# Three engines' orders of work within a turn laid out anew in a fused attention and quantised-linear kernel

### What is the reference?

```python
q = elu(ln(x) @ Wq.T + bq) + 1;  k = elu(ln(x) @ Wk.T + bk) + 1;  v = ln(x) @ Wv.T + bv   # 16 heads of 32
S_t = sum over s <= t of outer(k_s, v_s);  z_t = sum over s <= t of k_s    # per head: causal linear attention
o   = (q_t @ S_t) / max(q_t . z_t, 1e-6)
x1  = x + ln(o @ Wo.T + bo)
xq  = quantise(ln(x1)); wq = quantise(weight)     # FP6 E2M3 grid, one scale for each block of 32
out = x1 + ln(xq @ wq.T + bias)
```

### What was edited?

The order of the calls in the turns of ScalarE, VectorE and GpSimd is laid out anew. The calls are the same, and so are the functions that they call, with their waits. TensorE's and the DMA queue's programs are as before. The hunks stand in this order: ScalarE, VectorE (two), GpSimd.

```diff
@@ -672,73 +672,76 @@
 
                 if prev:
                     o_norm(i - 1, 2)
+                xd_hi(0)
+                if first:
+                    high("q")
+                    high("o")
                 k(0)
                 if first:
-                    high("q")
-                xd_hi(0)
+                    high("v")
                 if prev:
                     r_norm(i - 1, 2)
+                k(1)
+                k(2)
+                if prev:
                     o_norm(i - 1, 3)
-                k(1)
-                if first:
-                    high("o")
-                k(2)
+                k(3)
+                xd_hi(1)
+                if first:
+                    wf_high(0)
                 if prev:
                     r_norm(i - 1, 3)
-                k(3)
-                if first:
-                    high("v")
-                xd_hi(1)
-                f_norm(0)
+                if first:
+                    wf_high(1)
                 q(0)
                 q(1)
                 xd_hi(2)
-                if first:
-                    wf_high(0)
-                    wf_high(1)
+                f_norm(0)
                 q(2)
-                f_norm(1)
+                if first:
+                    wf_high(2)
+                    selectors()
                 q(3)
-                if first:
-                    wf_high(2)
+                xd_hi(3)
+                if first:
                     wf_high(3)
-                    selectors()
-                xd_hi(3)
                 if nxt:
                     x_norm(i + 1, 0)
                 kn(0)
+                f_norm(1)
+                if nxt:
+                    x_hi(i + 1, 0)
+                o_hi(0)
+                kn(1)
+                if nxt:
+                    x_norm(i + 1, 1)
                 f_norm(2)
-                if nxt:
-                    x_hi(i + 1, 0)
-                    x_norm(i + 1, 1)
-                o_hi(0)
+                f_norm(3)
                 state(0)
-                kn(1)
-                f_norm(3)
                 if nxt:
                     x_hi(i + 1, 1)
                     x_norm(i + 1, 2)
+                kn(2)
                 o_hi(1)
+                if cur:
+                    o_norm(i, 0)
                 state(1)
-                if cur:
-                    o_norm(i, 0)
-                kn(2)
-                if cur:
-                    r_norm(i, 0)
                 if nxt:
                     x_hi(i + 1, 2)
                     x_norm(i + 1, 3)
+                if cur:
+                    r_norm(i, 0)
                 o_hi(2)
                 state(2)
                 kn(3)
+                if nxt:
+                    x_hi(i + 1, 3)
                 if cur:
                     o_norm(i, 1)
-                if nxt:
-                    x_hi(i + 1, 3)
-                if cur:
-                    r_norm(i, 1)
                 o_hi(3)
                 state(3)
+                if cur:
+                    r_norm(i, 1)
 
             for b in range(NSEQ):
                 x_norm(0, b)
@@ -928,80 +931,83 @@
                         dve.wait_ge(f_biased, count(i - 1, b))
                         stats(i - 1, "f", b, f_out[b])
 
+                if nxt:
+                    x_stats(i + 1, 0)
                 if prev:
                     quantise(i - 1, 1)
+                if first:
+                    low("q")
+                    quantise_wf()
+                if prev:
                     r_stats(i - 1, 2)
-                phi_k(0)
-                if first:
-                    low("q")
+                if first:
+                    low("o")
                 if prev:
                     o_bias(i - 1, 3)
                 xd_lo(0)
+                phi_k(0)
                 if prev:
                     quantise(i - 1, 2)
+                scan(0)
                 phi_k(1)
-                if first:
-                    low("o")
-                scan(0)
+                f_bias(0)
+                phi_k(2)
+                scan(1)
                 if prev:
                     r_stats(i - 1, 3)
-                phi_k(2)
-                if first:
-                    quantise_wf()
-                scan(1)
-                f_bias(0)
+                if first:
+                    low("v")
+                phi_k(3)
+                if first:
+                    wf_low(0)
+                xd_lo(1)
                 f_stats(0)
                 if prev:
                     quantise(i - 1, 3)
-                phi_k(3)
-                xd_lo(1)
                 scan(2)
+                scan(3)
                 phi_q(0)
-                scan(3)
-                if nxt:
-                    x_stats(i + 1, 0)
+                if first:
+                    wf_low(1)
+                xd_lo(2)
                 phi_q(1)
-                f_bias(1)
-                f_stats(1)
-                xd_lo(2)
-                if first:
-                    wf_low(0)
-                    wf_low(1)
-                    low("v")
                 if nxt:
                     x_stats(i + 1, 1)
                 phi_q(2)
+                if first:
+                    wf_low(2)
                 product(2)
-                if nxt:
-                    x_stats(i + 1, 2)
+                f_bias(1)
                 phi_q(3)
                 product(3)
                 if first:
-                    wf_low(2)
-                    wf_low(3)
                     dve.wait_ge(small_loaded, 16 * N_SMALL)
                 f_bias(2)
+                if first:
+                    wf_low(3)
                 xd_lo(3)
                 invert()
-                f_stats(2)
-                v_bias(0)
                 for b in range(NSEQ):
                     divide(b)
-                if nxt:
-                    x_stats(i + 1, 3)
+                v_bias(0)
                 f_bias(3)
+                f_stats(1)
                 mask(0)
                 v_bias(1)
+                if nxt:
+                    x_lo(i + 1, 0)
+                    x_stats(i + 1, 2)
+                f_stats(2)
+                o_lo(0)
                 f_stats(3)
                 if nxt:
-                    x_lo(i + 1, 0)
-                o_lo(0)
+                    x_stats(i + 1, 3)
+                v_bias(2)
                 mask(1)
-                v_bias(2)
+                if nxt:
+                    x_lo(i + 1, 1)
                 if cur:
                     o_bias(i, 0)
-                if nxt:
-                    x_lo(i + 1, 1)
                 o_lo(1)
                 mask(2)
                 if cur:
@@ -1014,9 +1020,9 @@
                 o_lo(2)
                 if cur:
                     quantise(i, 0)
+                if nxt:
+                    x_lo(i + 1, 3)
                 mask(3)
-                if nxt:
-                    x_lo(i + 1, 3)
                 if cur:
                     r_stats(i, 1)
                     o_bias(i, 2)
@@ -1082,38 +1088,38 @@
 
                 if prev:
                     residual(i - 1, 2)
+                    dequantise(i - 1, 1)
                     rstd(i - 1, "r", 2)
-                    dequantise(i - 1, 1)
                     rstd(i - 1, "o", 3)
                     residual(i - 1, 3)
+                    dequantise(i - 1, 2)
                     rstd(i - 1, "r", 3)
                     rstd(i - 1, "f", 0)
-                    dequantise(i - 1, 2)
+                if nxt:
+                    rstd(i + 1, "x", 0)
                 output(0)
                 product(0)
-                if nxt:
-                    rstd(i + 1, "x", 0)
                 product(1)
                 if prev:
                     dequantise(i - 1, 3)
                     rstd(i - 1, "f", 1)
                 if nxt:
                     rstd(i + 1, "x", 1)
+                    rstd(i + 1, "x", 2)
                 output(1)
-                if nxt:
-                    rstd(i + 1, "x", 2)
                 if prev:
                     rstd(i - 1, "f", 2)
-                output(2)
-                if nxt:
-                    rstd(i + 1, "x", 3)
-                if prev:
                     rstd(i - 1, "f", 3)
-                output(3)
                 if cur:
                     rstd(i, "o", 0)
                     residual(i, 0)
+                output(2)
+                if nxt:
+                    rstd(i + 1, "x", 3)
+                if cur:
                     rstd(i, "r", 0)
+                output(3)
+                if cur:
                     rstd(i, "o", 1)
                     residual(i, 1)
                     dequantise(i, 0)
```

More of the change, by code:

```diff
@@ L674, in turn @@
                     o_norm(i - 1, 2)
+                xd_hi(0)
+                if first:
+                    high("q")
+                    high("o")
                 k(0)
                 if first:
-                    high("q")
-                xd_hi(0)
+                    high("v")
                 if prev:
```

(95 more changed lines are left out.)

### Where does the old version spend its time?

The page is one execution under the profiler, slowest core; times in us unless marked ns, Lnnn a source line. Parts: engine busy times, 40 slices in busy tenths (PEclk is TensorE's granted clock), DMA queues, the critical chain, the costliest instruction groups (busy, mean ns, idle before and its releaser), DMA issues.

```text
span 2615.4 us, 62366 instructions
## 1 busy us (share of the span) xinstructions
PE 2486.9 (95%) x24082; PEld 2057.8 (79%) x24082; DVE 2149.4 (82%) x4177; ACT 1138.5 (44%) x2058; POOL 1054.9 (40%) x1482
## 2 busy tenths in 40 slices
PE   5999999999999999999999999999999999999996
PEld 4778878778778778788787787787787877877885
DVE  6788888888888888888888888888888888888885
ACT  4444444444444444444444444444444444444442
POOL 1344444344443334443344433444433344333433
PEclk8999999999999999999999999999999999999998
DMA  4011101111011111011111011110111110111100
GB/s 152 22 42 48 44 28 32 40 48 44 29 40 40 40 48 44 28 32 40 48 47 33 32 40 40 48 44 28 39 33 48 48 40 28 36 40 48 32 25 25
DMA packets 57483, 107.55 MB, mean 41 GB/s; under 512 B 6768, under 2 KB 7152, under 8 KB 56816
## 3 DMA queue, kind: packets, MB, share of 16 engines
q1 hardware_dynamic: 57456, 107.18, 12.8%
HBM read 73.60 MB, written 33.55 MB: 41 GB/s over the span
## 4 chain that ended last, share of the span: by engine, by line
PE 45%; DVE 37%; issue 11%; ACT 4%; POOL 2%; DVEq 1%; ACTq 0%; POOLq 0%; DMA 0%; SPq 0%
PE work L345 9%; PE work L347 8%; PE work L346 8%; DVE kc L832 6%; PE score L436 4%; PE work L362 4%; PE work L462 4%; DVE QT L813 3%; PE work L455 3%; DVE A L875 3%; DVE KT L813 3%; DVE bn_x L790 2%; DVE amax L900 2%; DVE bn_r L790 2%; DVE bn_f L790 2%
## 5 line engine op out<-in xcount | busy, mean ns | idle before, releaser
L875 DVE TENSOR_TENSOR A<-score,causal 128x512 f32<-128x512 f32 x512 | 317.5, 682 | 42.5 <-PE score L436 42.4
L599 ACT ACTIVATE o_buf<-x_res,shift_r,rs_r 128x512 f32<-128x512 f32 x128 | 104.4, 815 | 399.6 <-POOL shift_r L1050 399.6
L1057 POOL TENSOR_TENSOR x_res<-x_res,o_buf 128x512 f32<-128x512 f32 x128 | 178.7, 1396 | 209.5 <-ACT o_buf L599 209.5
L595 ACT CAST xT_hi<-work 128x512 fp32r<-128x512 f32 x128 | 74.6, 583 | 384.6 <-PE work L362 384.6
L345 PE MATMUL work<-wv_hi,xT_hi 128*128 128x512 f32 x512 | 215.3, 420 | 0.0
L345 PE MATMUL score<-xT_hi,wk_hi 128*128 128x512 f32 x512 | 206.1, 403 | 6.6 <-issue 6.6
L1047 POOL TENSOR_TENSOR rs_f<-ve_f,minus_half 128x1 f32<-128x1 f32 x128 | 70.2, 549 | 339.6 <-DVE ve_f L794 339.6
L345 PE MATMUL score<-xT_hi,wq_hi 128*128 128x512 f32 x512 | 206.7, 404 | 0.0
L345 PE MATMUL work<-wo_hi,oT_hi 128*128 128x512 f32 x512 | 203.3, 397 | 2.9 <-DVE oT_lo L882 2.6
L346 PE MATMUL work<-wv_lo,xT_hi 128*128 128x512 f32 x512 | 201.2, 393 | 0.0
L347 PE MATMUL work<-wv_hi,xT_lo 128*128 128x512 f32 x512 | 200.9, 392 | 0.0
(11 more groups left out here) (130 smaller groups left out, 6734.7 us busy)
## 6 DMA issues: line engine op xcount, KB each, us to landing
x_in<-in_x SPq DMA_DIRECT2D x128, 256.0 KB, 2.8
x_res<-in_x SPq DMA_DIRECT2D x128, 256.0 KB, 2.6
out<-f_buf SPq DMA_DIRECT2D x96, 256.0 KB, 2.0
out<-xd SPq DMA_DIRECT2D x32, 256.0 KB, 2.0
V<-in_wk SPq DMA_DIRECT2D x1, 1024.0 KB, 6.6
QT<-in_wq SPq DMA_DIRECT2D x1, 1024.0 KB, 7.6
kc<-in_wo SPq DMA_DIRECT2D x1, 1024.0 KB, 9.6
A<-in_wf SPq DMA_DIRECT2D x1, 1024.0 KB, 11.6
```

The costliest lines, as they stand in the source:

```text
L875: nc.vector.tensor_tensor(A[:, j, :, :], score_bank[j][:], causal[:].unsqueeze(1).to_broadcast([P, G, P]), ALU.mult).then_inc(a_set, 1)
L1057: nc.gpsimd.tensor_tensor(x_res[:, b, :], x_res[:, b, :], o_buf[:, b % 2, :], ALU.add).then_inc(r_set, 1)
```

### What were the times without the change?

| | before |
|---|---|
| median of 3 runs | 2616.3 us |
| the profiled execution's own time | 2617.22 us |
| span of its profile | 2615.4 us |
| mean granted TensorE clock | 0.994 of full speed |
| TensorE matmul (PE) busy | 2486.9 us, 95% of the span |
| VectorE (DVE) busy | 2149.4 us, 82% |
| ScalarE (ACT) busy | 1138.5 us, 44% |
| GpSimd (POOL) busy | 1054.9 us, 40% |
| the chain that ended last, by engine | PE 45%, DVE 37%, issue 11%, ACT 4%, POOL 2% |

### What was expected?

TensorE, matmuls busy 95% of the span, was taken to bound the kernel. Of 2.3 us a turn in two waits, 2.0 us over 31 turns gave 62 us: 2616 - 62 = 2554 us, range 2538 to 2588 us.

### Did it help?

New time over old: 0.9709, so faster.

| | before | after |
|---|---|---|
| median | 2616.16 us (4 runs) | 2539.51 us (4 runs, 2537.71 to 2543.44) |
| ratio, 95% interval | | 0.9709 [0.9692, 0.9726] |
| profiled execution / its span | 2617.22 / 2615.4 us | 2537.71 / 2535.9 us |
| granted TensorE clock | 0.994 | 0.993 |
| one turn, denominators to denominators, mean of 31 | 79.75 us | 77.28 us |

The median fell by 76.7 us. In the profiled executions the first and the last start of the denominators (L411) stand at 59.3 and 2531.7 us before and at 57.5 and 2453.3 us after. So the 31 turns between them gave 76.6 us of the 79.5 us by which the span fell; the part ahead of them gave 1.8 and the end 1.1.

What follows compares the result with a forecast made beforehand.

Steps and rivals of the forecast that it cites:

- the wait before the denominators: TensorE behind VectorE at L411: 40.0 us in 30 waits, 1.3 us a turn, to be removed by moving two statistics sets.
- the one before attend(3): TensorE behind VectorE at L455: 29.8 us in 31 waits; with x_lo first most of 1.0 us a turn should go.
- two sets of statistics: f_stats(1) and x_stats(2) on VectorE, moved behind the denominators: 2.2 us, more than the 1.3 us wait, into idle time.
- GpSimd's later dequantise(3): GpSimd makes output(0) and both products first; dequantise(3) ends some 2 us later, about 1 us before TensorE needs it.
- The way to a slower kernel: Late xd(3) or q holds TensorE 3 us a turn; net 0.7 us slower, 2638 us; slower by over 0.2%: 0.08.
- 69.8 us is about all that a new order can take out there: TensorE's two steady-turn waits together, 40.0 and 29.8 us; 2.0 of 2.3 us a turn expected, 62 us.
- each wait can be taken out and counted for itself: The waits before the denominators and attend(3), 1.3 and 1.0 us a turn, were summed to 2.3 us a turn.
- collisions may eat part of the gain: Collisions were expected to possibly reduce the gain; no separate size was given, 2.0 of 2.3 us a turn expected.

### Why the time fell, and where the prediction was right and wrong

**The main cause.** Before the change VectorE set the length of a turn. From the masks of sequence 3 to the product ahead of the denominators it worked almost without a break, and it reached TensorE late: TensorE waited 40.0 us in all before the denominators (L411) and 29.8 us before attend(3) (L455). The main cause of the gain is that two sets of norm statistics, f_stats(1) and x_stats(2), moved out of that stretch into the half of the turn where VectorE has slack. With them alone put back into the new kernel the time rises from 2539.5 to 2589.1 us, by 49.6 us, and the wait before the denominators is back with 50.3 us. With the new order behind the denominators alone, which takes them out of the old kernel (and moves other calls behind the denominators about), it falls from 2617.2 to 2576.4 us.

The second cause is x_lo(3) ahead of mask(3): put back alone, 31.1 us are lost. The third part is the new first half of the turn on ScalarE and VectorE, with GpSimd's new order: with these as they were before, and the first two causes in place, the kernel took 2564.6 us, 25.1 us more than the new one. The three losses sum to 105.8 us, more than the 76.7 us of the whole. They overlap, so none of them is a share of it.

**Right: which waits.** The prediction named the wait before the denominators and the one before attend(3), and both are gone from the steady turns: L411 behind the product 40.0 to 0 us, L455 29.8 to 0 us, with 3.9 us come in at L462, where the second half of attend(3) now waits for the masks.

**Right: two sets of statistics are more than the wait before the denominators needs, and free behind it.** The prediction gave them 2.2 us a turn. VectorE's stretch from the end of the masks to the last product is 2.5 us shorter (38.8 to 36.3 us). That is not the statistics alone: VectorE also lost 1.9 us a turn less there to GpSimd (below), and idled longer for other engines (2.8 us in place of 1.4). With the statistics put back the stretch is 38.1 us. In the half that took them in, no wait of TensorE for them came up.

**Right: GpSimd's later dequantise(3).** The prediction had it end some 2 us later and about 1 us before TensorE needs it. It ends 1.6 us later against TensorE's transposes of xd(3), and 1.4 us ahead of them. The way to a slower kernel that the prediction gave, a late xd(3) or q that holds TensorE by 3 us a turn, did not occur: no such wait stands in the steady turns.

**Wrong in size: "69.8 us is about all that a new order can take out there", and of it 62.** The turns between the first and the last denominators gave 76.6 us, 2.47 us a turn against 2.0 forecast. The measured 2539.5 us lies inside the range, but only 1.5 us above its lower end. The matmul rows, from which the sum was made, count a wait from the modelled end of the last matmul. Matmuls of 512 columns are shown 0.39 us long though one follows the other every 0.23 us. Before:

```profile
1137.32 0.39 PE L347 MATMUL work<-wo_hi,oT_lo 128*128 128x512 f32 x1
1138.68 1.16 PE L455 MATMUL work<-QT,S 128*128 128x128 f32 x8 [0.97 <-DVE xT_lo L804]
```

From start to start these are 1.36 us, and 0.23 us in the new kernel (1102.32 to 1102.55): the wait before attend(3) cost 1.13 us where its row says 0.97. Before the denominators the last work is the transposes of xd(3). From their start to that of the denominators it was 1.95 us before (1175.60 to 1177.55) and is 0.53 us now (1139.59 to 1140.12): 1.42 us, where the row says 1.35. The first half of attend(3) takes 1.09 us before its second starts in the old kernel and 1.21 us in the new one, so 0.12 us goes back. Together that is 2.43 us a turn, 75.3 us over 31 turns, of the 76.6 us measured.

The weight-load rows of the same waits are larger. Before:

```profile
PEld work L411 <- issue: 55.7, 32, 9.3
PEld work L455 <- DVE xT_lo L804: 42.9, 31, 1.4
```

After, L411 has 10.0 us and L462 behind the masks 10.8 us:

```profile
PEld work L462 <- DVE A L878: 10.8, 31, 0.4
PEld work L411 <- issue: 10.0, 32, 4.7
```

So 55.7 + 42.9 - 10.0 - 10.8 = 77.8 us, beside the 79.5 us by which the span fell; the matmul rows give 49.0 + 29.8 - 4.5 - 3.9 = 70.4 us. The weight-load sum comes near in part because two of its terms are too long and of opposite sign: the wait before attend(3) is 1.38 us in its row where it cost 1.13 us, and the one for the masks, 0.35 us a turn, where it cost 0.12 us.

The Trainium skill, "Perfetto Trace Analysis", section "Identifying the Most-Contended Engine", says that matmul busy time is a poor measure of how close TensorE is to its peak, because matmuls are pipelined, and that the share of peak arithmetic and the busy share of weight loads are to be used. This trace shows room by both shares: matmul busy of 95% left 128.5 us, weight loads of 79% left 557.6 us, and 79.5 us were won, so it does not decide between them. What it does show is that the waits in matmul rows are too short, by 0.16 and 0.07 us at the two places.

**Wrong in reasoning, without harm here: that each wait can be taken out and counted for itself.** x_lo(3) ahead of mask(3) in the old order alone made the kernel slower, 2627.6 against 2617.2 us. TensorE came to f(1) earlier and waited there for xd_lo(1), 21.4 us in the steady turns against none before, and the wait before the denominators even rose from 40.0 to 43.4 us. The chain of waits of the kernel before had said so (start, us, what):

```profile
1051.64 1.05 PE work L462 x32
1052.72 0.59 ACT oT_hi L648
...
1055.87 2.48 DVE A L875 x4
1058.35 0.60 DVE xT_lo L804
...
1097.01 0.70 DVE kc L268
1097.85 1.08 PE work L411 x32
```

It leaves TensorE at the end of attend(2) and comes back to it at the denominators. attend(3) and the wait before it are not on it. The sum held because the same change shortened VectorE's stretch by 2.5 us, about as much as both waits together (2.3 us by the rows).

**Wrong in sign: "collisions may eat part of the gain".** They fell. In a turn of the kernel before, GpSimd's sum of x_res held the quantising product of VectorE until the sum ended at 1065.65, and GpSimd's product held a 128x4 copy until 1088.45:

```profile
1064.36 1.29 POOL L1057 TENSOR_TENSOR x_res<-x_res,o_buf 128x512 f32<-128x512 f32 x1 [1.35 <-ACT o_buf L599]
...
1086.36 2.09 POOL L268 TENSOR_TENSOR kc<-kc,QT 128x512 f32<-128x512 f32 x1 [2.27 <-DVE QT L813]
```

```profile
1064.44 1.76 DVE L908 TENSOR_TENSOR q<-o_buf,rxs 128x512 fp8e4<-128x512 f32 x1
...
1087.41 1.07 DVE L837 COPY KT<-kc 128x4 f32<-128x4 f32 x1
```

Alone they take 0.69 and 0.17 us. A third, of 1.42 us at 1081.51, brings it to 2.7 us a turn ahead of the denominators. In the new kernel one of this size is left there, xs with 0.96 in place of 0.17 us, so VectorE loses 1.9 us a turn less. The Trainium skill, "SBUF — State Buffer", section "Who interferes with whom", tells that VectorE and GpSimd share one pair of SBUF ports, that whichever instruction holds it blocks the other until it ends, and that an element-wise product of two SBUF inputs and some copies are among those that need it. The trace agrees for these rows: the copy ends at 1088.48, with GpSimd's product at 1088.45.

How much of the 76.7 us this is, is open. It is not the main part, since with the statistics put back and the collisions still few (VectorE busy 2095.1 us) 49.6 us were lost. Building the new order up in steps leaves room for it. The new second half with x_lo(3) ahead of mask(3) took 2564.6 us. With quantise(3) behind xd_lo(1) as well it took 2553.0 us, though VectorE's busy time rose from 2116.4 to 2129.1 us: this step took away TensorE's wait before f(1), 11.4 us in the steady turns. The last 13.5 us to 2539.5 us lie in the rest of the new first half and in GpSimd's order, which were not taken apart.

### What carries over to other kernels?

Waits of the bottleneck engine add up only if all lie on the ring that sets the period. Follow the chain of waits once around a turn: if it passes a wait by on another engine, removing that wait alone moves it to the next meeting point (here nothing was gained and 10 us were lost), and it pays once the other engine's stretch is shorter (here 31.1 us). To size a wait of TensorE, take the distance from the start of the matmul ahead of it to the start of the one behind it, less the same distance where nothing waits; the matmul rows are too short, and the weight-load rows can be too long. And move work that nobody waits for soon (here statistics of 1.12 us each) out of the stretch in which its engine is late.

### What did the runs show of the hardware?

A tiny instruction can be the dear one: a VectorE copy of 128x4 elements took 0.17 us alone and 1.07 us behind a GpSimd product, and a tensor_scalar of 128x16 took 0.17 us alone and up to 1.32 us (in the kernel with quantise(3) behind xd_lo(1)). Over the kernel VectorE's busy time fell by 60.7 us and GpSimd's by 60.4 us, with no instruction taken away, only by another order of the calls.
